# Input loads of a macaron transformer kernel spread over three DMA queues, and its store over two

### Which function is being tuned?

```python
x = x + 0.5 * ffn(LN(x))
x = x + retrieve(LN(x))
x = x + 0.5 * ffn(LN(x))

def ffn(x):       # one head of attention, then eight experts, all of them used
    q, k, v = x @ Wq + bq, x @ Wk + bk, x @ Wv + bv
    x = x + softmax(q @ k.T / sqrt(128)) @ v @ Wo + bo
    gates = softmax(x @ Wg + bg)
    return x + sum(gates[:, e] * (relu(x @ W1[e] + b1[e]) @ W2[e] + b2[e]) for e in range(8))   # 128 -> 512 -> 128

def retrieve(x):  # diff = pos[None, :] - pos[:, None]
    weights = sigmoid(decay_logit) ** maximum(diff - 1, 0) * (diff > 0)
    return (((x * q_scale) @ (x * k_scale).T) * weights) @ x * out_scale
```

### Which lines change?

- x is loaded by token tile: tile 0 from SyncE's queue, tile 1 from ScalarE's, each 64 KB with a semaphore of its own. The statistics and the transpose of a tile wait for that tile alone.
- The identity is loaded from GpSimd's queue, ahead of that engine's first memsets. ScalarE's queue has tile 1 of x first and the parameters second.
- The result is stored by tile: tile 1 from ScalarE's queue once VectorE has written it, tile 0 from SyncE's queue once both are written. SyncE waits for both.

```diff
--- before.py
+++ after.py
@@ -163,8 +163,9 @@
         context_ps = (up_ps[3][:, 0:P], side[0][:, 0:P])
 
 
-        x_in, ident_in, wattn_in, params_in, shapes_in = (
-            sem(n) for n in ("x_in", "ident_in", "wattn_in", "params_in", "shapes_in"))
+        x_in = [sem(f"x_in{t}") for t in range(TL)]
+        ident_in, wattn_in, params_in, shapes_in = (
+            sem(n) for n in ("ident_in", "wattn_in", "params_in", "shapes_in"))
         w_in = [sem(f"w_in{e}") for e in range(NE)]
         zeros_set, mhalf_set = sem("zeros_set"), sem("mhalf_set")
         whi_in = {e: sem(f"whi_in{e}") for e in DMA_CASTS}
@@ -199,7 +200,7 @@
         qk_scale_done, key_scale_done, row_scale_done = (
             sem(n) for n in ("qk_scale_done", "key_scale_done", "row_scale_done"))
         rsc_ready, pT_done, r_ready, rx_done = (sem(n) for n in ("rsc_ready", "pT_done", "r_ready", "rx_done"))
-        stored = sem("stored")
+        stored = [sem(f"stored{t}") for t in range(TL)]
 
         block = ctx.enter_context(nc.Block())
 
@@ -253,7 +254,7 @@
 
         @block.sync
         def _(sp):
-            sp.dma_start(xs[:, :, :], x).then_inc(x_in, 16)
+            sp.dma_start(xs[:, 0, :], x[:, 0, :]).then_inc(x_in[0], 16)
             sp.dma_start(wattn[:, :], attn_weights).then_inc(wattn_in, 16)
             for e in range(NE):
                 sp.dma_start(wraw[:, e, :, :], experts[:, e, :, :]).then_inc(w_in[e], 16)
@@ -269,8 +270,9 @@
                     sp.dma_start(shp[:, :, :, :], decay_shapes).then_inc(shapes_in, 16)
 
             sp.wait_ge(x_done, TL)
-            sp.dma_start(out, xs[:, :, :]).then_inc(stored, 16)
-            sp.wait_ge(stored, 16)
+            sp.dma_start(out[:, 0, :], xs[:, 0, :]).then_inc(stored[0], 16)
+            for t in range(TL):
+                sp.wait_ge(stored[t], 16)
 
         @block.tensor
         def _(pe):
@@ -465,8 +467,8 @@
             fill(WARM)
 
             pe.wait_ge(ident_in, 16)
-            pe.wait_ge(x_in, 16)
             for t in range(TL):
+                pe.wait_ge(x_in[t], 16)
                 last = pe.transpose(down_ps[1][:, tile(t)], xs[:, t, :], ident)
             last.then_inc(xT_ready, 1)
             fill(FILL["xT"])
@@ -553,7 +555,7 @@
                 act.copy(gT[:, :], side[1][0:NE, 0:SEQ]).then_inc(gT_done, 1)
 
 
-            act.dma_start(ident, identity).then_inc(ident_in, 16)
+            act.dma_start(xs[:, 1, :], x[:, 1, :]).then_inc(x_in[1], 16)
             act.dma_start(pcol[:, :], params).then_inc(params_in, 16)
             act.preload_act_table_set("natural_log_exp_and_others")
             for k in range(PHASES):
@@ -590,6 +592,8 @@
                     for t in (1, 0):
                         act.wait_ge(center_done, 1 + TL - t)
                         act.activation(xs[:, t, :], fold_ps[t], ACT.Copy, scale=0.5).then_inc(xs_done, 1)
+            act.wait_ge(x_done, 1)
+            act.dma_start(out[:, 1, :], xs[:, 1, :]).then_inc(stored[1], 16)
 
         @block.vector
         def _(dve):
@@ -780,8 +784,8 @@
                     norm_stats(2, t)
 
             dve.memset(zeros[:, :].bitcast(F32), 0.0).then_inc(zeros_set, 1)
-            dve.wait_ge(x_in, 16)
             for t in range(TL):
+                dve.wait_ge(x_in[t], 16)
                 norm_stats(0, t)
             normalise(0)
             dve.wait_ge(params_in, 16)
@@ -846,6 +850,7 @@
                     pool.tensor_tensor(wlo[:, e, n, cols], wraw[:, e, n, cols], whi[:, e, n, cols].bitcast(F32), ALU.subtract
                                        ).then_inc((w1lo_done, w2lo_done)[n][e], 1)
 
+            pool.dma_start(ident, identity).then_inc(ident_in, 16)
             pool.memset(mhalf[:, :], -0.5).then_inc(mhalf_set, 1)
             pool.memset(euler[:, :], math.e).then_inc(euler_set, 1)
             pool.wait_ge(mhalf_set, 1)
```

### What does the profiler show before the change?

The page is one execution under the profiler, slowest core; times in us unless marked ns, Lnnn a source line. Parts: engine busy times, 40 slices in busy tenths (PEclk is TensorE's granted clock), DMA queues, the critical chain, the costliest instruction groups (busy, mean ns, idle before and its releaser), DMA issues.

```text
span 78.8 us, 1583 instructions; the slowest of 8 cores (77.7 to 78.8 us)
## 1 busy us (share of the span) xinstructions
PE 74.0 (94%) x547; PEld 69.5 (88%) x547; DVE 53.9 (68%) x147; ACT 52.5 (67%) x131; POOL 25.3 (32%) x30
## 2 busy tenths in 40 slices
PE   4999999999999999998999699999999999999970
PEld 4979989889999999997989579899999999999950
DVE  1266736790498469999599457367857789999850
ACT  1433664999999999994060256439999999997000
POOL 1034001999999963899230300000000000000000
PEclk9999999999999999999999999999999999999998
DMA  1979999992048899200000000000006900000001
GB/s 22 258 197 199 291 320 328 308 362 102 4 139 194 278 291 291 87 0 0 0 0 0 0 0 8 0 0 0 0 4 170 347 23 0 0 0 0 4 0 67
DMA packets 2919, 8.46 MB, mean 107 GB/s; under 512 B 464, under 2 KB 864, under 8 KB 2912
## 3 DMA queue, kind: packets, MB, share of 16 engines
q1 hardware_dynamic: 2336, 7.23, 31.0%
q0 software_dynamic: 288, 1.05, 4.7%
q10 hardware_dynamic: 288, 0.09, 0.5%
HBM read 8.22 MB, written 0.15 MB: 106 GB/s over the span
## 4 chain that ended last, share of the span: by engine, by line
PE 51%; DMA 14%; DVE 11%; issue 9%; ACT 8%; POOL 2%; POOLq 1%; DVEq 0%
DMA gbc<-gate_rows 9%; PE down_ps L415 6%; PE down_ps L411 5%; PE down_ps L412 5%; PE up_ps L364 5%; PE up_ps L365 4%; PE up_ps L370 4%; ACT hF L538 4%; DMA xs<-x_rows 4%; ACT whi L495 3%; DVE down_ps L710 3%; PE up_ps L351 3%; PE down_ps L312 2%; PE down_ps L399 2%; PE up_ps L280 2%
## 5 line engine op out<-in xcount | busy, mean ns | idle before, releaser
L846 POOL TENSOR_TENSOR wlo<-wraw,whi 128x512 fp32r<-128x512 f32 (+1 forms) x16 | 19.8, 1264 | 9.0 <-DVE zlo L655 6.6
L538 ACT ACTIVATE hF<-up_ps,pcol 128x256 f32<-128x256 f32 x42 | 17.3, 472 | 2.2 <-PE up_ps L351 1.9
L364 PE MATMUL up_ps<-zhi,wlo 128*128 128x256 f32 x54 | 16.1, 298 | 0.0
L365 PE MATMUL up_ps<-zhi,whi 128*128 128x256 f32 x54 | 15.1, 280 | 0.0
L415 PE MATMUL down_ps<-hlo,whi 128*128 128x256 f32 x52 | 14.8, 285 | 0.3 <-DVE hlo L680 0.3
L370 PE MATMUL up_ps<-zlo,whi 128*128 128x256 f32 x54 | 15.1, 279 | 0.0
L411 PE MATMUL down_ps<-hhi,wlo 128*128 128x256 f32 x52 | 14.9, 286 | 0.0
L412 PE MATMUL down_ps<-hhi,whi 128*128 128x256 f32 x52 | 14.5, 279 | 0.0
L680 DVE TENSOR_TENSOR hlo<-hF,hhi 128x512 fp32r<-128x512 f32 x15 | 10.3, 688 | 2.9 <-ACT hhi L545 1.6
L280 PE MATMUL up_ps<-zeros 128*128 128x256 f32 x55 | 10.6, 339 | 1.2 <-DVE zeros L782 1.2
L415 PEld LDWEIGHTS down_ps<-hlo,whi 128*128 128x128 f32 x52 | 9.8, 188 | 0.7 <-DVE hlo L680 0.7
(11 more groups left out here) (128 smaller groups left out, 116.0 us busy)
## 6 DMA issues: line engine op xcount, KB each, us to landing
wraw<-experts SPq DMA_DIRECT2D x8, 512.0 KB, 11.7
gbc<-gate_rows SPq DMA_DIRECT2D x4, 512.0 KB, 6.3
whi<-experts POOLq DMA_DIRECT2D x2, 512.0 KB, 5.8
shp<-decay_shapes SPq DMA_DIRECT2D x1, 384.0 KB, 8.6
wattn<-attn_weights SPq DMA_DIRECT2D x1, 260.0 KB, 3.6
xs<-x_rows SPq DMA_DIRECT2D x1, 128.0 KB, 2.8
out_rows<-xs SPq DMA_DIRECT2D x1, 128.0 KB, 1.7
ident_t<-identity ACTq DMA_DIRECT2D x1, 64.0 KB, 3.0
```

Source lines behind the costliest of these rows:

```text
L364: pe.matmul(dst, w1lo[:, e, tile(d)], zhi[:, :], start=True, stop=False)
L365: pe.matmul(dst, w1hi[:, e, tile(d)], zhi[:, :], start=False, stop=False)
L538: act.activation(h, up, ACT.Relu, bias=pcol[:, COL_B1 + n:COL_B1 + n + 1]).then_inc(relu_done, 1)
L846: pool.tensor_tensor(wlo[:, e, n, cols], wraw[:, e, n, cols], whi[:, e, n, cols].bitcast(F32), ALU.subtract).then_inc((w1lo_done, w2lo_don ...
```

### What were the times without the change?

| | before |
|---|---|
| median of 3 runs | 81.88 us (81.02 to 83.02) |
| the profiled execution's own time | 80.64 us |
| its span, slowest core | 78.8 us (cores 77.7 to 78.8) |
| granted TensorE clock, mean of each core | 0.995 to 1.000 |
| busy: TensorE, VectorE, ScalarE, GpSimd | 94%, 68%, 67%, 32% of the span |
| moved from and to HBM | 8.22 MB read, 0.15 MB written |

### What did the forecast say?

The prediction took TensorE as busy for 94% of the span, with the change acting at the two ends. Head 0.14 plus store 0.1, about 0.25 to 0.5 us off 81.88, gave 81.5 us, range 80.5 to 82.5.

### Did it help?

The edit cost 3.5% of the run time.

| | before | after |
|---|---|---|
| median of 4 runs | 81.56 us | 83.63 us (83.4 to 84.04) |
| the profiled execution's own time | 80.64 us | 83.6 us |
| its span, slowest core | 78.8 us | 81.8 us |
| spans of the cores | 77.7 to 78.8 us | 78.6 to 81.8 us |
| TensorE busy | 94% | 92% |

The kernel became slower: ratio 1.0348, 95% interval 1.031 to 1.0387, against a forecast of 81.5 us (80.5 to 82.5). One core of the eight, core 2, has the span of before, 78.6 us; the other seven have 80.5 to 81.8.

A forecast was written before the change was run, and what follows sets the result against it.

The forecast's parts named there:

- the identity has some 5 us: Head of the kernel: the identity, issued on GpSimd's queue near 0.7 us, is needed at 5.71; no wait expected.
- The rival: Head: identity from GpSimd's queue lands about 6.6 us, u's transposes 0.9 us or more late, 83.6 us; over 2% slower: 0.06.
- x in two halves gains 0.25 us: Head: halving x over two queues and overlapping tile 0's statistics saves 0.1 to 0.4 us, 0.25 in the middle.
- What the head gives is not all kept: ScalarE, first weight cast: the activation behind it would meet the cast, so of 0.25 us earlier only 0.14 is kept.
- The store in two halves gains 0.1 us: End of the kernel: half of the 1.7 us store leaves earlier and the other half is smaller, gaining 0.1 us.
- The parameters keep their place: Head, loads: the parameters' load keeps its place; no size was given.

### Why was the prediction wrong?

**The main cause.** The identity, moved to GpSimd's queue, landed at 6.4 us (median of the cores) instead of 3.7, and TensorE, which transposes x with it right after the 15 warm-up multiplications end at 4.75, stood idle for 1.4 to 2.8 us. That is the whole loss, to a few tenths of a microsecond. With only the identity's load moved and all else as before the kernel took 84.37 us, ratio 1.048; with the whole change in place and only TensorE's dependence on the identity at the head taken away (multiplications by a constant tile in place of the transposes), 80.69 us, ratio 1.004.

**Why it costs 2 us and more.** The loss has two parts.

- The delay itself: the first transpose of the normalised rows starts at 7.42 instead of 5.67 us (medians).
- The rate after it: seven of eight cores go on after the idle time at half rate, 1.2 GHz, until 10.4 to about 13 us, and take 7.5 to 8.5 us from that transpose to the experts' first multiplication where a core at full rate takes 6.4. The one core that stayed at full rate has a span of 78.6 us, the others 80.5 to 81.8, and the slowest of eight is what counts.

The half rate is mostly not a fall. TensorE starts at half rate on every core of both kernels. Before the change it worked on from the warm-up, with at most 0.7 us of idle time, and reached full rate at 4.3 to 6.4 us. After it, six of the seven slow cores were still at half rate when the warm-up ended (15 multiplications in 3.57 us), and the idle time put off the rise; one had reached full rate, idled 2.82 us and fell back.

With 30 warm-up multiplications in place of 15, TensorE was busy until the identity was there or up to 0.4 us short of it, all cores reached full rate within the warm-up, and the ratio was 1.019 instead of 1.035: about half of the loss is the half rate, about half the delay. The Trainium skill, TensorE: Matmul & The Clock Gate, section What's actually happening, says that the slow clock is the default and that activity lifts it; the traces agree, as the first warm-up multiplications start 0.21 us apart on every core and those after the rise 0.12.

Between the slowest core before and the slowest after, 3.76 us were lost up to the experts' first multiplication (12.32 to 16.08), and about 0.8 of them came back later, as the spans differ by 3.0. Part of it may be the broadcast of the gates: before, it took 7.21 us on the chain and VectorE idled 1.2 us for it; after, it took 4.8 us and VectorE didn't wait.

**The steps of the prediction.**

1. *That the identity has some 5 us, from an issue near 0.7 to the first transpose of u at 5.71, and nothing waits for it.* This step failed, on three sizes. It was needed not at 5.71 us but at 4.54, where the transposes of x started before: they stand ahead of those of u in TensorE's program. Its issue began at 1.23 and took 0.72 us, and not near 0.7 with 0.4, as those of the other two queues. And its landing took 4.8 to 6.1 us, for which the prediction had no number: the 3.0 us that it had read for the same 64 KB were from ScalarE's queue. At 6.4 us the identity missed even 5.71.
2. *The rival: the identity lands at about 6.6 us and the kernel takes 83.6 us.* This is what happened, landing and time both (6.63 on the slowest core, 83.63 us), but all ways to be slower by over 2% were given a chance of 0.06, without a reason against this one, while its row for GpSimd's queue, 5.8 us for 512 KB, was the only evidence on that queue. Its mechanism was half right: it had the transposes of u 0.9 us late, they were 1.75 late, and it did not have the half rate. That its 83.6 us came out is in part luck: 0.9 us on 81.88 makes 82.8, and the rest it put to three queues sharing the first microseconds.
3. *x in two halves gains 0.25 us.* Right at VectorE, if anything more: it starts on the rows of u at 4.88 us (median) instead of 5.27. It was worth nothing here, since TensorE got to them at 7.4.
4. *What the head gives is not all kept.* It was not put to the test, as the head gave nothing. With the identity's wait taken away, the experts started at 12.45 us against 12.2 before, on a constant tile whose multiplications themselves cost up to 0.43 us.
5. *The store in two halves gains 0.1 us.* Right: from the last write of the result to the last instruction it is 2.1 us before (76.71 to 78.8) and 2.0 after (79.81 to 81.8).
6. *The parameters keep their place.* Their place, but not their time: second in ScalarE's queue they took 3.5 to 4.9 us before and 4.3 to 5.2 after.

**Why the identity is late.** With the attention weights and the experts' weights held back until the identity had landed, the identity took 3.55 us (median) instead of 5.2, and the parameters 1.9 to 3.4 instead of 4.3 to 5.2. So, against the 3.7 us at which it landed before: 0.5 us is the later issue, 1.65 us is sharing the DMA engines with weights that were issued around it, and what is left, about 0.6 us, goes with GpSimd's queue. The last two are a rough split. Without the weights the identity took about 1.4 us longer from GpSimd's queue than 64 KB of x from ScalarE's (2.0 to 2.2 us); with them, as second load of ScalarE's queue, it took 4.4 to 5.2 us, nearly as long as from GpSimd's. The Trainium skill, DMA: Bandwidth & Descriptors, section Issuing engines are not separate DMA queues, says that loads from all queues run on the same 16 engines and interleave, and that a further queue saves only the time of issuing; the runs agree, by the 1.65 us that the weights of SyncE's queue cost the identity in GpSimd's, and the issue of GpSimd's queue, 0.72 us, was no saving.

### What carries over to other kernels?

A short load that gates the first useful instruction belongs first in its queue, ahead of the large weights in time. Another queue doesn't take it out of their way: the same 28 KB took about 2.5 us as the first load of a queue, 3.5 to 4.9 as the second and 7.2 to 8.2 as the third, and 64 KB from GpSimd's queue took 5.2. The place alone isn't it: as the second, with the weights issued about 0.5 us later, the 28 KB took 2.1 to 3.6. Nor is the first place free: with the identity first in ScalarE's queue again, and tile 1 of x moved behind tile 0 in SyncE's, the identity landed at 2.8 to 3.6 us, but the attention weights came one place later, TensorE waited for them on the slowest core, and the kernel took 82.14 us, ratio 1.018.

To see when a load is needed, look for the first instruction that waits for it in its engine's order, and not for where it stands in the chain of waits. Here the identity had landed at 3.7 us and was first used at 4.5, so it had some 0.8 us to spare and not 5.

Where TensorE is warmed up and then waits, price the wait twice: as delay, and as the work behind it at half rate. Look whether the warm-up's own rows have become short before it ends; here, on most cores, they had not. A warm-up should last until the data is there.

### What did the runs show of the hardware?

- TensorE began at half rate on every core of every kernel here, and with work from 1.18 us on it came to full rate at 4.3 to 6.4 us in the kernel before, which idled for 0.7 us at most, and at 4.5 to 7.3 us in warm-ups of 30 multiplications.
- In the changed kernel (profiled twice) and in the one with the identity alone moved, 20 of 24 cores had a warm-up at half rate to its end. After idle times of 0.9 to 3.1 us 16 of them went on at half rate, until 9.1 to 13.4 us, and 4 at full rate. Of the other 4 cores, 3 went on at full rate and one, after 2.82 us, at half. What decides between them the runs didn't show. Two of the cores that went on at full rate, with the identity alone moved, fell to half at 8.0 and 8.5 us, while busy, after idle times of 1.5 and 2.1.
- The granted clock in the records showed 0.50 where a core had been at full rate and fell back, in every trace here, and 1.00 where a core was still at the half rate it had begun with. The lengths of like instructions showed both.
- A load issued from GpSimd's queue began its issue at 1.23 us and took 0.72 us for it; the first loads of the other two queues began at 0.73 and took 0.4.
- 28 KB took 8.06 us to land when issued at 1.64 us, third in its queue and beside the weights.
